# Order of PoolE's first jobs in an eight-core transformer kernel: identity before diagonal

### Which function is being tuned?

```python
def _layernorm(x, g, b):
    m = jnp.mean(x, axis=-1, keepdims=True)
    v = jnp.var(x, axis=-1, keepdims=True)
    return (x - m) * jax.lax.rsqrt(v + LN_EPS) * g + b
xn = _layernorm(x, ln_g, ln_b)            # x (8, 64, 128) on one core, already normed once
xfn = _layernorm(xf, tln_g, tln_b)        # xf, the context: (8, 64, 96) on one core
q = (xn @ q_w + q_b).reshape(B, T, H, dh)     # H = 16 heads of dh = 8
k = (xfn @ k_w + k_b).reshape(B, N, H, dh)
v = (xfn @ v_w + v_b).reshape(B, N, H, dh)
att = jnp.einsum('bthd,bnhd->btnh', q, k) / np.float32(np.sqrt(dh))
w = jax.nn.softmax(att, axis=2)
y = jnp.einsum('btnh,bnhd->bthd', w, v).reshape(B, T, D)
...
x = x + jnp.tanh(g_xattn[0]) * _L0_xattn_ref(_layernorm(x, axis=-1), ctx_768, ...)
x = x + jnp.tanh(g_ffn[0]) * _L0_ffn_ref(_layernorm(x, axis=-1), ...)
# and so on for layers 1, 2 and 3
```

### What does the change do?

Only PoolE's order changes: the first word of `constants`, which fills `ident` and `minus_half` and then writes the ones of the identity, now stands ahead of `diagonal` instead of behind it. The other two words of `constants`, the clearing of `vd_small` and the power for the context, stay behind both.

```diff
 POOL_ORDER = """
-diagonal constants*3 resets normA0.0 normA0.1 spreadA0.0.0 spreadA0.0.1 spreadA0.1.0 spreadA0.1.1 normA0.0 normF0.0
+constants diagonal constants*2 resets normA0.0 normA0.1 spreadA0.0.0 spreadA0.0.1 spreadA0.1.0 spreadA0.1.1 normA0.0 normF0.0
```

### What does the profiler show before the change?

How to read it: one execution, slowest core, us unless ns; L and a number is a source line. 1 busy time by engine, 2 the same in 40 slices (tenths; PEclk the granted TensorE clock), 3 DMA queues, 4 the chain that set the end, 5 groups by cost and what they waited for, 6 DMA issues and landing times.

```text
span 246.8 us, 5542 instructions; the slowest of 8 cores (244.9 to 246.8 us)
## 1 busy us (share of the span) xinstructions
PE 230.8 (94%) x1985; PEld 189.8 (77%) x1985; DVE 188.7 (76%) x675; ACT 108.1 (44%) x251; POOL 109.2 (44%) x161
## 2 busy tenths in 40 slices
PE   5899998998999999999999999999999999988991
PEld 5547667877976999879998989988897788577671
DVE  3875599867989678896789767868677768985975
ACT  2377764622144621426223443226533962295150
POOL 7581236088315863555442354563012843621511
PEclk9999999999999999999999999999999999999998
DMA  6998844670009300067500500020000000000000
GB/s 136 244 342 280 294 136 156 167 177 3 1 31 224 94 3 1 6 166 252 210 0 3 173 3 0 0 87 3 3 3 1 0 4 0 0 3 0 3 22 23
DMA packets 6851, 20.05 MB, mean 81 GB/s; under 512 B 1700, under 2 KB 2664, under 8 KB 6440
## 3 DMA queue, kind: packets, MB, share of 16 engines
q1 hardware_dynamic: 6824, 19.70, 27.3%
HBM read 19.34 MB, written 0.35 MB: 80 GB/s over the span
## 4 chain that ended last, share of the span: by engine, by line
PE 80%; DVE 5%; DMA 4%; ACT 4%; POOL 4%; issue 2%; SPq 0%; POOLq 0%; DVEq 0%; ACTq 0%
PE ps L1735 16%; PE ps L1714 13%; PE ps L1715 13%; DMA work<-c_scratch 3%; PE ps L756 3%; PE ps L932 3%; PE ps L915 2%; PE ps L923 2%; POOL work L1818 2%; PE ps L809 2%; PE ps L1185 2%; PE ps L1144 2%; PE ps L2138 2%; PE ps L2194 1%; DMA c_scratch<-cw_rows 1%
## 5 line engine op out<-in xcount | busy, mean ns | idle before, releaser
L1818 POOL TENSOR_TENSOR work<-work 128x256 f32<-128x256 f32 x64 | 45.5, 729 | 50.3 <-DMA work<-c_scratch 26.6
L1782 ACT ACTIVATE work<-ps 128x256 f32<-128x256 f32 x88 | 33.0, 383 | 55.7 <-PE ps L1715 55.6
L1735 PE MATMUL ps<-raw,work 128*128 128x128 f32 x352 | 47.3, 277 | 0.6 <-POOL work L1818 0.6
L1831 DVE SCALAR_TENSOR_TENSOR work<-work,ps 128x256 f32<-128x256 f32 x88 | 36.4, 415 | 14.1 <-ACT work L1782 13.7
L1735 PEld LDWEIGHTS ps<-raw,work 128*128 128x128 f32 x352 | 44.4, 192 | 3.0 <-POOL work L1818 1.0
L1714 PE MATMUL ps<-yT_expert,raw 128*128 128x256 f32 x144 | 43.9, 387 | 0.3 <-DVE work L1838 0.3
L1715 PE MATMUL ps<-yT_expert,raw 128*128 128x256 f32 x144 | 42.8, 379 | 0.0
L1838 DVE SCALAR_TENSOR_TENSOR work<-work,ps 128x256 f32<-128x256 f32 x88 | 36.6, 417 | 2.1
L1715 PEld LDWEIGHTS ps<-yT_expert,raw 128*128 128x128 f32 x144 | 27.4, 190 | 3.7
L1714 PEld LDWEIGHTS ps<-yT_expert,raw 128*128 128x128 f32 x144 | 23.3, 190 | 4.2 <-DVE work L1838 2.1
L688 POOL TENSOR_TENSOR raw<-raw,minus_half 128x2 f32<-128x2 f32 (+3 forms) x11 | 8.8, 798 | 27.0 <-DVE raw L720 15.4
(11 more groups left out here) (275 smaller groups left out, 428.1 us busy)
## 6 DMA issues: line engine op xcount, KB each, us to landing
work<-c_scratch SPq DMA_DIRECT2D x24, 256.0 KB, 5.7
raw<-in_experts SPq DMA_DIRECT2D x3, 1152.0 KB, 15.1
raw<-in_experts SPq DMA_DIRECT2D x4, 768.0 KB, 10.9
raw<-in_experts SPq DMA_DIRECT2D x2, 960.0 KB, 12.7
w_x<-in_w_x SPq DMA_DIRECT2D x1, 896.0 KB, 17.6
w_c<-in_w_c SPq DMA_DIRECT2D x1, 576.0 KB, 6.8
raw<-in_experts_up SPq DMA_DIRECT2D x1, 512.0 KB, 9.5
raw<-in_experts_down SPq DMA_DIRECT2D x1, 512.0 KB, 10.8
```

The source lines that it names most:

```text
L1735: last = nc.tensor.matmul(d_bank[:, i * P:(i + 1) * P], prod[:, i * P:(i + 1) * P], weight(K, p, j, 2), start=j == 0 and i == 0, stop=j == ...
L1782: act.activation(V.th[n % 3], K.bank[up_bank(p, g, j)][:, 0:GC], ACT.Tanh, scale=0.5).then_inc(K.th_ready.sem, 1)
L1818: pool.tensor_tensor(prod, prod, V.c[:, r, :], ALU.mult).then_inc(K.hid_made.sem, 1)
L1831: dve.scalar_tensor_tensor(out=V.gate[n % 2], in0=V.th[n % 3], scalar=1.0, in1=bank[:, 0:GC], op0=ALU.add, op1=ALU.mult).then_inc(K.gate_m ...
```

### How long did it take before?

| | us |
|---|---|
| time, median of 3 runs | 248.65 |
| the profiled execution's own time | 248.6 |
| its span, slowest core (core 3) | 246.8 |
| spans of the 8 cores | 244.9 to 246.8 |
| TensorE busy (PE) | 230.8 (94%) |
| VectorE busy (DVE) | 188.7 (76%) |
| PoolE busy (POOL) | 109.2 (44%) |
| ScalarE busy (ACT) | 108.1 (44%) |

### What was predicted before the run?

TensorE was taken as the bound (busy 230.8 of 246.8 us). The slowest core's sum, minus 0.0 to 0.7 us, likeliest 0.3, gave 248.65 - 0.3 = 248.35 us, 8 times in 10 between 247.5 and 249.0 us.

### Faster or slower?

Slower: a run takes 2.1% more time than it did.

| | before | after |
|---|---|---|
| time, median of 4 | 248.46 us | 253.44 us |
| the same without the disturbed execution (see below) | 248.27 us | 253.44 us |
| the profiled execution's own time | 248.6 us | 253.35 us |
| its span, slowest core | 246.8 us (core 3) | 251.2 us (core 2) |
| spans of the 8 cores | 244.9 to 246.8 us | 244.9 to 251.2 us |

The kernel became slower: ratio 1.021, 95% interval 1.0187 to 1.0232, which is 253.44 - 248.27 = 5.2 us. The interval holds 2%, so whether the loss is over 2% stays open. The forecast was 248.35 us in a range of 247.5 to 249.0.

What follows compares the result with a forecast made beforehand.

Steps and rivals of the forecast that it cites:

- the start moves: TensorE's warm-up, released by PoolE's identity, starts 1.19 us earlier, at about 1.56 us.
- PoolE's other work does not matter: PoolE does the same work; the diagonal, finished about 2.7 us instead of 1.9, has its first reader at 10.80 us.
- the transposes do not move: On core 3 warm-up and context tie before the transposes at 7.29 us; an earlier warm-up gives 0 to 0.15 us.
- the gain: On core 1 the transposes wait for the warm-up until 8.02 us; the change can give back 0.7 us there.
- likeliest gain of 0.3 us: Sum for the slowest core: minus 0.0 to 0.7 us, likeliest 0.3 us.
- the outside case: TensorE idles a microsecond after the warm-up, then matmuls run slow: about 250 us; slower by over 2% given 0.01.
- the price of that case: Matmuls at 421 ns against 274 ns each: the front up to the first keys loses about 1 to 2 us.

### Why was the prediction wrong?

**The main cause.** Building the identity first started TensorE's warm-up matmuls 1.1 us earlier, at 1.65 us instead of 2.75, while the work they bridge to, the transposes of the normed context, could start no earlier, since it hangs on loaded data. In the profiled execution TensorE then sat idle for 0.65 to 1.43 us on seven of eight cores. Each of the four executions had one to three cores with a low mean clock. On the three of the profiled execution the granted clock fell from 1.00 (2.4 GHz) to 0.50 (1.2 GHz) between 9 and 10 us and stayed there for 10 to 14 us, while the first attention ran. Over all four executions such a core had a span of 248.2 to 252.1 us instead of 244.5 to 246.4, and the time is that of the slowest core: 253.44 us against 248.27. With the early start and the new order kept and four more warm-up matmuls in the idle stretch, the kernel took 248.23 us (248.25 before the change) with no such core in ten executions; with the old order and the context written twice, so that it came later and an idle stretch opened, three of four executions had one or two such cores and the median was 253.98 us. The Trainium skill, "TensorE: Matmul & The Clock Gate", Part 1, has 1.2 GHz as the idle and 2.4 GHz as the busy level of the clock and lets the engine's recent activity choose between them; the traces agree as to the levels, with 1.00 and 0.50 and nothing else in a stretch that holds no change.

**Right: the start moves, and PoolE's other work does not matter.** The forecast had the warm-up start 1.19 us earlier, near 1.56 us; it started at 1.65. The diagonal came later without a reader that lost more than 0.3 us by it: with the new order and TensorE's start held back to 2.81 us the kernel took 248.57 us against 248.25, ratio 1.0014.

**Right: on most cores the transposes do not move.** They were said to be tied to the context, at 7.29 us on core 3, and that is where they start after, now behind 1.07 us of idle time.

**Right for the transposes of one core, not shown in the metric: the gain.** The forecast gave core 1 back 0.7 us, since there the warm-up had run past the context. Its transposes moved from 8.02 to 7.16 us. Its span went from 245.7 to 245.0, but that core's span differs from 244.6 to 246.6 between executions of the kernel before, so one pair shows nothing. The forecast's likeliest gain of 0.3 us for the slowest core did not come in the metric. Whether it would without the clock is open: with the idle stretch filled the ratio was 1.0009 (0.9996 to 1.0022), but there the four more matmuls take the head start away again where the warm-up is slow (transposes at 8.09 us on core 1).

**Wrong: idle time on TensorE ahead of the real work was taken as free.** The forecast's sum had no term for the pause. It named what happened, a pause of a microsecond behind the warm-up and slow matmuls after it, but only as the outside case, with a chance of 0.01 for a loss over 2%, and gave no reason for holding it so unlikely. It is the main case: all four executions had it on some core, and the loss was 5.2 us. One core in four, which is the count (8 of 32 in four executions), sounds mild, but with eight cores and the slowest taken nearly every execution pays. The trace of before held the hint: the warm-up ended within 0.3 us of the transposes' start on every core, so it left no pause there.

**Wrong: the price of that case.** It was put at 1 to 2 us, as if only the matmuls up to the first keys would be slow. The low clock lasted far longer. On core 2 eight matmuls of the scores took 1.99 us instead of 1.09 both at 14.66 and at 20.50 us, and the core was 6.35 us behind its neighbour core 3 when they ran at the same pace again, 0.44 of it from its later context. So the slow clock cost this core about 5.9 us, not 1 to 2. The spans differ by 6.3 us, so hardly anything was absorbed later: TensorE is the bound (94% busy before the change), and here time lost on it at the front was time lost at the end.

**What stays open.** Which core falls is not decided by the length of the pause alone: in one execution core 7 idled 1.42 us and kept its clock, core 2 idled 0.89 us and lost it. Nor is it decided by how busy TensorE was between 6 and 9 us: core 2 was busy 1.85 us of the 3, cores 3 and 7, which kept the clock, 1.34 and 1.26. The three cores that fell were the ones with the latest contexts (VectorE started on the context at 4.12 to 4.30 us there, at 3.41 to 3.99 on the other five, core 7 being the 3.99). With the context written twice under the old order the one core that fell in the profile was again the one with the latest context (4.27 us, the others 3.48 to 4.18). That is two executions, and no more than a hint. The Trainium skill, "TensorE: Matmul & The Clock Gate", Part 1, says that the window in which the clock's monitor counts activity runs freely and does not start anew with a kernel. This would fit, and the equal warm-ups before the change agree with it: all started at 2.75 us, and they took 4.30 to 5.49 us from core to core. No run here isolated where in that window a kernel starts.

### What carries over to other kernels?

Warm-up matmuls are a bridge, and both of its ends count: when the start of such a bridge is moved forward, lengthen it by as much, so that it still reaches the real work on the core whose data comes last. Here four more matmuls for a start 1.1 us earlier were enough, though pauses up to 0.73 us remained. Ahead of any change that makes TensorE ready earlier than its data, ask what the clock does in the pause, and look at the clock of every core, not only at that of the slowest or at a mean: a fall on one core in four sets the time of an eight-core kernel.

### What did the runs show of the hardware?

- The clock fell although no single pause after the warm-up's start was longer than 1.43 us. On core 0 of the changed kernel TensorE was busy 0.08 us of the 1.50 before its transposes and 0.83 of the next 1.10, and the clock was down right after that. Core 7, which kept its clock, was busy 0.30 and 0.78 us of the same two stretches. In the kernel with the context written twice core 6 paused for 1.63 us and kept its clock too.
- Once down it came back late, though TensorE was nearly always busy: on core 0 for 8.44 of the 9 us from 10 to 19 at a clock of 0.50. Why it comes back so late is not known from these runs. The windows of core 0:

```profile
6.40:7.90 1.50, 0.08 (x1) 1.00 0.71 214
7.90:9.00 1.10, 0.83 (x6) 1.00 1.03 271
9.00:10.00 1.00, 0.74 (x3) 0.53 1.00 233
10.00:19.00 9.00, 8.44 (x46) 0.50 1.01 330
19.00:20.00 1.00, 1.00 (x3) 0.85 0.98 313
20.00:24.00 4.00, 4.00 (x22) 1.00 0.84 276
```

- How long the warm-up takes to reach its quick pace differs from core to core, though it starts at the same time. In the kernel before the quick records of core 5 begin between 5 and 6 us, those of core 7 near the end of the warm-up, and cores 1 and 6 have none: all of their warm-up records last 421 ns or more (shortest, median and longest of core 1):

```profile
L809 PE MATMUL ps<-ident x24: 421/421/579, 2.7 to 7.8; 128*128 128x128 f32 x24
```

- Pauses of 0.57 to 0.73 us before the transposes, seen on three cores in the profiles of the two kernels that kept their time, let no clock fall. Nor did 0.65 us on core 4 of the changed kernel.
- The clock column reads 1.00 also in the first microseconds, where the warm-up's records last 421 ns, and later 274 on the cores that reach that pace. There the pace is read from durations, not from the column.
